# Four more three-pass down products, and the ratio row by DMA

## The chip, the cores and the metric

One core of a Trainium2 chip runs the whole program. The metric is the device time of one execution in microseconds; the time of a kernel is the median of its runs.

## What is computed

Eight sequences of 512 tokens, 128 features each, go through three stages: a token embedding with one attention block, a tower of four layers of linear attention with feed-forward, and a mixture of experts. The change lies in the last one, which the reference computes so:

```python
logits = jnp.einsum('btd,de->bte', x, Wg)
probs = jax.nn.softmax(logits, axis=-1)
top_p, _top_i = jax.lax.top_k(probs, K)            # K = 2
top_p = top_p / jnp.sum(top_p, axis=-1, keepdims=True)
b2_sum = jnp.sum(b2, axis=0)
out = jnp.zeros_like(x)
for i in range(K):
    w_in = x * top_p[..., i:i + 1]
    h = jax.nn.gelu(jnp.einsum('btd,edf->ebtf', w_in, W1) + b1[:, None, None, :], approximate=False)
    out = out + jnp.einsum('ebtf,efd->btd', h, W2) + b2_sum
```

Every token goes through all 8 experts (128 to 512 to 128 features) twice, once scaled by each of its two gate probabilities. Input and output are float32.

## The kernel before, in words

The expert stage begins at about 731 us and takes the sequences one after the other. A sequence is 32 units: 8 experts times 4 blocks of 128 hidden features. For each unit u:

- TensorE makes the up product (128x128 weights, 512 columns) into one of four PSUM banks, in three passes (`up`, L1515 to L1517): the weights and the input are each held as a high part, rounded to float32r, and a low part, and the passes are high by high, high by low, low by high.
- VectorE multiplies it by the ratio row into `z2`, names `hT` in the rows (`second`, L998). The input is scaled by the first probability; the second probability over the first is the ratio, one number per token, and `rb` holds the ratios of a sequence as a row in all 128 partitions. `rb` has two halves that take turns.
- ScalarE applies Gelu with bias to the bank in place (L1222) and to `z2` (L1223).
- VectorE adds the two into the hidden tile of the unit, one of four (`kT`, `qT`; L1017).
- TensorE adds the down product of the hidden tile to one PSUM bank that collects all 32 units. For the 20 units in `WHOLE` this is one float32 matmul (L1552; the profile shows it as two records, "x2"). For the 12 in `SPLIT` it is three float32r passes (`down_split`, L1530 to L1532).

For a unit in `SPLIT`, GpSimd makes the parts of the hidden tile (`split_hidden`): the high part by a multiplication with one into a float32r tile (L568), then the low part as the difference (L571). There are two buffers of each, and the split product of unit u is issued two units later (`SPLIT_LAG`). VectorE waits for the low part of unit u - 4 before it overwrites that hidden tile.

The order on every engine is written out by hand as a loop over the units. TensorE runs three units ahead with the up products: its turn for unit u is up product u + 3 (from unit 29 on, that of the next sequence), the split product of unit u - 2 if there is one, and the whole product of u if it is whole.

Between the units stands the gate of the next sequence, at units that `AT` and `GATE_AT` name: the sum h + x (GpSimd, at the end of the sequence before), statistics (VectorE, unit 2), normalisation (GpSimd, unit 1), transposes (TensorE, 8), logits (TensorE, 12), top two and their gap (VectorE, 15), ratio = e to the gap (GpSimd, 15, `gate_ratio`), first probability (VectorE, 18), scaled input (GpSimd, 17, `gate_input`, L556), its transposes (TensorE, 21), its high part (ScalarE, 24) and low part (VectorE, 26). The ratio row is made behind those transposes (`input_transposes`, L1507): four matmuls with the ratio column, broadcast, as weights and the identity as the moving tile, into a PSUM bank, which ScalarE copies to `rb` (L1212, unit 25). The result of the sequence before is biased (ScalarE, 1), transposed (TensorE, 3), added (VectorE, 6) and stored by SP.

The split weights of the down products, `w_dn`, are loaded in four parts during the tower's four layers and split there by GpSimd (L358, L361).

Of the kernel before, what the change touches and what calls it, by code (L numbers as in the profile page):

```python
# [7 lines left out]
P = 128  # L8
B = 8
# [26 lines left out]
AT = dict(result_T=3, result=6, stats=2, gate_T=8, transposed=11, logits=12, top=15, share=18, input_T=21,  # L36
          input_hi=24, ratios=25, input_lo=26)
GATE_AT = dict(norm=1, ratio=15, input=17)

SPLIT = [u for u in range(E * J) if u % 2 and u not in (3, 5, 19, E * J - 1)]
WHOLE = [u for u in range(E * J) if u not in SPLIT]
SPLIT_LAG = 2
DN_COLS = -(-len(SPLIT) // LAYERS) * P

# [19 lines left out]
def build(nc, ids, emb, pos, consts, tok_w, tok_rows, attn_w, attn_bo, ffn_w, moe_up, moe_dn, moe_down, moe_c, out):  # L66
# [7 lines left out]
    with ctx:  # L74
        def sb(name, shape, dt=F32):
            return ctx.enter_context(nc.sbuf_tensor(name, shape, dt))

        def sem(name):
            return ctx.enter_context(nc.semaphore(name))
# [95 lines left out]
        gx, xs, gT = n[0], nrm[0], nrm[1][:, :, :].rearrange("p t d -> p (t d)")  # L175
        HB = [i % 2 for i in range(len(SPLIT))]
        z2 = [hT[i] for i in range(2)]
        g2 = [pr[1][0], pr[1][1]]
        hid_hi = [sb(f"hid_hi{i}", [P, S], F32R) for i in range(2)]
        hid_lo = [sb(f"hid_lo{i}", [P, S], F32R) for i in range(2)]  # L180
        hid = [kT[0], kT[1], qT[0], qT[1]]

        ps = ctx.enter_context(nc.psum_tensor("ps", [P, 8, 512], F32))

        def bank(i):
            return ps[:, i, :]
# [43 lines left out]
        gden_ready, p1_ready = sem("gden_ready"), sem("p1_ready")  # L230
        x1_hi_ready, x1_ready, rb_ready, moe_hi_ready, moe_split = (
            sem(k) for k in ("x1_hi_ready", "x1_ready", "rb_ready", "moe_hi_ready", "moe_split"))

        hid_hi_ready, hid_split, hid_used = sem("hid_hi_ready"), sem("hid_split"), sem("hid_used")
        mz_ps, mz2_ready, mg_ready, mh_ready, my_ps, myT_ready, myT_ps, out_ready = (
# [14 lines left out]
        def turn(b):  # L250

            return bass.ds((b % 2) * S, S)
# [17 lines left out]
        def _(sp):  # L270
# [31 lines left out]
            sp.dma_start(w_f[:, :], ffn_w[LAYERS]).then_inc(d_f, 16)  # L302
            with sp.Fori(0, B) as b:
                sp.wait_ge(out_ready, b + 1)
                sp.dma_start(out[bass.ds(b, 1)].rearrange("b (t p) d -> p (b t) d", p=P),
                             h_tok[:, bass.ds(b * T, T), :]).then_inc(d_out, 16)
            sp.wait_ge(d_out, 16 * B)


        @block.gpsimd  # L310
        def _(pool):
# [235 lines left out]

            def gate_ratio(stp, b):

                pool.wait_ge(gap_ready, b + 1)  # L550
                stp.done(pool.tensor_tensor(ratio[:, :], e_t[:, :], gap[:, :], ALU.pow))
                pool.tensor_tensor(gden[:, :], ratio[:, :], one_t[:, :], ALU.add).then_inc(gden_ready, 1)
# [8 lines left out]
            def split_hidden(b, i, wait_used):  # L561

                at = b * len(SPLIT) + i
                pool.wait_ge(mh_ready, b * (E * J) + (SPLIT[i] + 1))
                if wait_used:
                    pool.wait_ge(hid_used, at - 1)
                src = hid[SPLIT[i] % 4][:, :]
                pool.tensor_tensor(hid_hi[HB[i]][:, :], src, one_t[:, 0:1].broadcast_to([P, S]), ALU.mult  # L568
                                   ).then_inc(hid_hi_ready, 1)
                pool.wait_ge(hid_hi_ready, at + 1)  # L570
                pool.tensor_tensor(hid_lo[HB[i]][:, :], src, hid_hi[HB[i]][:, :].bitcast(F32), ALU.subtract  # L571
                                   ).then_inc(hid_split, 1)

            def experts(b, first=False, last=False):

                if not last:
                    stp = gate_steps(b + 1)
                    gate_sum(b + 1)
                for i, u in enumerate(SPLIT):
                    split_hidden(b, i, i >= 2 or not first)  # L580
                    if not last:
                        if u == GATE_AT["norm"]:
                            gate_norm(stp, b + 1)
                        if u == GATE_AT["ratio"]:
                            gate_ratio(stp, b + 1)
                        if u == GATE_AT["input"]:
                            gate_input(b + 1)
                if not last:
                    stp.close()
# [6 lines left out]
            gate_norm(stp, 0)  # L596
            gate_ratio(stp, 0)
            gate_input(0)
# [10 lines left out]
        def _(dve):  # L609
# [395 lines left out]
            def experts(b, first=False, last=False):  # L1005
                for u in range(E * J):
                    if u + 1 < E * J:
                        second(b, u + 1)
                    elif not last:
                        dve.wait_ge(rb_ready, b + 2)  # L1010
                        second(b + 1, 0)
# [19 lines left out]
            input_lo(0)  # L1031
            dve.wait_ge(rb_ready, 1)
            second(0, 0)
# [8 lines left out]
        def _(act):  # L1042
# [168 lines left out]
            def ratios(b):  # L1211
                act.activation(rb[:, turn(b)], bank(GLB), ACT.Copy).then_inc(rb_ready, 1)  # L1212

            def out_bias(b):
                act.wait_ge(my_ps, b + 1)
                act.activation(yT[0][:, :], bank(MYB), ACT.Identity, bias=b2_twice[:, 0:1]).then_inc(myT_ready, 1)  # L1216

            def experts(b, first=False, last=False):
                for u in range(E * J):
                    act.wait_ge(mz2_ready, b * (E * J) + (u + 1))  # L1220
                    b1 = c_moe[:, E + u:E + u + 1]
                    act.activation(bank(MZB[u % 4]), bank(MZB[u % 4]), ACT.Gelu, bias=b1)  # L1222
                    act.activation(g2[u % 2][:, :], z2[u % 2][:, :], ACT.Gelu, bias=b1).then_inc(mg_ready, 1)  # L1223
                    if u == 1 and not first:
                        out_bias(b - 1)
                    if not last:
                        if u == AT["transposed"]:
                            gate_transposed(b + 1)
                        if u == AT["input_hi"]:
                            input_hi(b + 1)  # L1230
                        if u == AT["ratios"]:
                            ratios(b + 1)

# [11 lines left out]
        def _(pe):  # L1245
# [255 lines left out]

            def input_transposes(b):

                pe.wait_ge(xs_ready, b + 1)
                transposes(pe, GTB, lambda t: xs[:, t, :])
                for t in range(T):
                    ins = pe.matmul(bank(GLB)[:, t * P:(t + 1) * P], ratio[:, t:t + 1].broadcast_to([P, P]), ident,  # L1507
                                    start=True, stop=True)
                ins.then_inc(xs_ps, 1)
# [54 lines left out]

            input_transposes(0)
            pe.wait_ge(d_down, 16)
# [77 lines left out]
```

## Time and profile before

| what | value |
|---|---|
| median of 3 runs | 1145.09 us (1144.57 to 1146.99) |
| profiled execution | 1147.19 us, span 1145.4 us |
| granted TensorE clock, mean | 0.987 |
| PE busy | 1051.7 us (92%) |
| DVE busy | 871.3 us (76%) |
| ACT busy | 722.7 us (63%) |
| POOL busy | 657.4 us (57%) |

PE is TensorE, DVE VectorE, ACT ScalarE, POOL GpSimd, SP the engine that issues DMAs. The shares are over the whole span; the expert stage is the last 36% of it. The times of a timeline are counted from the start of the span. Matmuls are pipelined: the time from one start to the next tells what a matmul costs, and the duration of one overlaps the next. The same holds, by some 0.1 us, for VectorE and ScalarE.

### The profile page before, as it was taken

What the parts mean: (1) busy time and instruction counts of PE and PEld (TensorE: products, weight loads), DVE (VectorE), ACT (ScalarE), POOL (GpSimd) and SP (SyncE); (2) the same over time, 40 slices, a digit from 0 to 9 for tenths busy, and PEclk for the clock granted to TensorE, in tenths of its full rate; (3) what the DMA queues carried; (4) which work ended last, traced back from release to release, by engine and by line L of the source; (5) the groups of instructions that cost most, each with busy time, mean ns of one, the idle gap of its engine ahead of it and who ended that gap; (6) DMA issues with size and microseconds to landing.
All of it is one profiled execution on the core that took longest, in us unless ns stands there. A gap on an engine that the chain in (4) does not pass through costs nothing.

```text
span 1145.4 us, 19566 instructions
## 1 busy us (share of the span) xinstructions
PE 1051.7 (92%) x5408; PEld 751.3 (66%) x5408; DVE 871.3 (76%) x2428; ACT 722.7 (63%) x1280; POOL 657.4 (57%) x961
## 2 busy tenths in 40 slices
PE   5998888698998899898998989899999999999998
PEld 3766655576667766776667756576767666676765
DVE  2777888888766886588757773488888888888886
ACT  2333555465565545655565645588888788888886
POOL 7633367775318642475318641477776767677755
PEclk9999999799999999999999999999999999999999
DMA  5100000000000010000000000000000000000000
GB/s 169 36 0 0 0 1 19 1 0 12 26 19 1 0 38 0 20 0 12 25 19 1 0 1 0 1 1 10 1 9 0 9 0 9 6 3 9 0 10 9
DMA packets 9329, 13.74 MB, mean 12 GB/s; under 512 B 1344, under 2 KB 6848, under 8 KB 9152
## 3 DMA queue, kind: packets, MB, share of 16 engines
q1 hardware_dynamic: 8256, 11.08, 3.2%
q0 software_dynamic: 1024, 2.10, 0.7%
q8 instruction: 19, 0.31, 0.1%
q14 instruction: 30, 0.25, 0.1%
HBM read 11.08 MB, written 2.10 MB: 12 GB/s over the span
## 4 chain that ended last, share of the span: by engine, by line
PE 66%; DVE 15%; issue 9%; POOL 6%; ACT 2%; DVEq 0%; DMA 0%; POOLq 0%; ACTq 0%
PE ps L1552 12%; PE ps L1335 7%; PE ps L263 5%; PE ps L1515 5%; PE ps L1516 5%; PE ps L1517 5%; PE ps L1426 3%; PE ps L1385 2%; PE ps L1305 2%; PE ps L1306 2%; PE ps L1307 2%; PE ps L1531 2%; PE ps L1530 2%; PE ps L1532 2%; DVE st L618 2%
## 5 line engine op out<-in xcount | busy, mean ns | idle before, releaser
L1222 ACT ACTIVATE ps<-ps,c_moe 128x512 f32<-128x512 f32 x256 | 169.1, 661 | 61.5 <-DVE hT L998 59.9
L998 DVE TENSOR_TENSOR hT<-ps,rb 128x512 f32<-128x512 f32 x256 | 175.3, 685 | 38.2 <-PE ps L1517 32.6
L1223 ACT ACTIVATE pr<-hT,c_moe 128x512 f32<-128x512 f32 x256 | 182.8, 714 | 0.0
L1335 PE MATMUL ps<-g,w_f 128*128 128x512 f32 x320 | 164.3, 595 | 0.0
L1515 PE MATMUL ps<-x_hi,w_up_hi 128*128 (+1 forms) x256 | 157.8, 616 | 1.6 <-issue 1.6
L1107 ACT ACTIVATE g<-ps,w_f 128x512 f32<-128x512 f32 x160 | 108.2, 689 | 61.6 <-PE ps L1307 61.3
L319 POOL TENSOR_TENSOR st_ve<-st_var,eps_t 128x4 f32<-128x4 f32 x80 | 16.7, 209 | 196.8 <-DVE st_var L630 196.8
L458 POOL TENSOR_TENSOR cm<-cm 128x136 f32<-128x136 f32 x192 | 91.0, 474 | 64.9 <-DVE cm L863 51.4
L1305 PE MATMUL ps<-x_hi,w_hi 128*128 128x512 f32 x160 | 101.7, 636 | 12.6 <-DVE x_lo L649 12.6
L1516 PE MATMUL ps<-x_lo,w_up_hi 128*128 (+1 forms) x256 | 100.7, 393 | 0.0
L1517 PE MATMUL ps<-x_hi,w_up_lo 128*128 (+1 forms) x256 | 100.7, 393 | 0.0
L1017 DVE TENSOR_TENSOR kT<-ps,pr 128x512 f32<-128x512 f32 x128 | 87.8, 686 | 8.8 <-ACT pr L1223 6.9
L1017 DVE TENSOR_TENSOR qT<-ps,pr 128x512 f32<-128x512 f32 x128 | 87.7, 685 | 8.8 <-ACT pr L1223 7.2
L568 POOL TENSOR_TENSOR hid_hi<-kT,one_t 128x512 fp32r<-128x512 f32 x56 | 58.3, 1041 | 62.4 <-DVE kT L1017 62.4
L815 DVE TENSOR_TENSOR x<-ps,x 128x512 f32 (+1 forms) x64 | 44.0, 688 | 62.8 <-PE ps L263 51.1
L1552 PE MATMUL ps<-qT,w_down 128*128 128x512 f32 x176 | 90.0, 593 | 0.1
L1552 PE MATMUL ps<-kT,w_down 128*128 128x512 f32 x144 | 74.3, 597 | 1.9 <-ACT yT L1216 1.0
L571 POOL TENSOR_TENSOR hid_lo<-kT,hid_hi 128x512 fp32r<-128x512 f32 x56 | 73.0, 1304 | 4.4
L1515 PEld LDWEIGHTS ps<-x_hi,w_up_hi 128*128 128x128 f32 x256 | 48.4, 189 | 38.9 <-issue 34.5
L1065 ACT ACTIVATE hT<-ps,w_f 128x512 f32<-128x512 f32 x40 | 31.0, 778 | 66.2 <-PE ps L263 66.1
L263 PEld LDWEIGHTS ps<-con,n 128*128 128x128 f32 x352 | 43.0, 145 | 45.4 <-issue 41.3
L1516 PEld LDWEIGHTS ps<-x_lo,w_up_hi 128*128 128x128 f32 x256 | 48.4, 189 | 36.5 <-issue 32.6
(164 smaller groups left out, 2619.7 us busy)
## 6 DMA issues: line engine op xcount, KB each, us to landing
w_f<-ffn_w SPq DMA_DIRECT2D x5, 515.5 KB, 3.3
w_up<-moe_up SPq DMA_DIRECT2D x4, 512.0 KB, 3.6
out<-h_tok SPq DMA_DIRECT2D x8, 256.0 KB, 2.3
w_down<-moe_down SPq DMA_DIRECT2D x1, 1280.0 KB, 10.3
w_la<-attn_w SPq DMA_DIRECT2D x4, 257.0 KB, 2.7
w_dn<-moe_dn SPq DMA_DIRECT2D x4, 192.0 KB, 4.1
x<-emb,idx POOLq DMA_INDIRECT x32, 2.6
pos_sb<-pos SPq DMA_DIRECT2D x1, 256.0 KB, 2.9
```

The costliest lines, as they stand in the source:

```text
L263: last = pe.transpose(bank(dst)[:, t * P:(t + 1) * P], src_tile(t), ident)
L998: dve.tensor_tensor(z2[u % 2][:, :], bank(MZB[u % 4]), rb[:, turn(b)], ALU.mult).then_inc(mz2_ready, 1)
L1017: dve.tensor_tensor(hid[u % 4][:, :], bank(MZB[u % 4]), g2[u % 2][:, :], ALU.add).then_inc(mh_ready, 1)
L1107: act.activation(g[u % 4][:, :], bank(ZB[u % 4]), ACT.Gelu, bias=w_f[:, c:c + 1]).then_inc(g_ready, 1)
L1222: act.activation(bank(MZB[u % 4]), bank(MZB[u % 4]), ACT.Gelu, bias=b1)
L1223: act.activation(g2[u % 2][:, :], z2[u % 2][:, :], ACT.Gelu, bias=b1).then_inc(mg_ready, 1)
L1305: pe.matmul(dst, w1_hi[:, w], h_hi[s], start=True, stop=False)
L1335: ins = pe.matmul(bank(YB[s]), w_f[:, FF + j * P:FF + (j + 1) * P], g[u % 4][:, :], start=(j == 0), stop=(j == J - 1))
L1515: pe.matmul(dst, w_up_hi[:, w], x1_hi[:, turn(b)], start=True, stop=False)
L1516: pe.matmul(dst, w_up_hi[:, w], x1_lo[:, turn(b)], start=False, stop=False)
L1517: pe.matmul(dst, w_up_lo[:, w], x1_hi[:, turn(b)], start=False, stop=True).then_inc(mz_ps, 1)
L1552: ins = pe.matmul(bank(MYB), w_down[:, w:w + P], hid[u % 4][:, :], start=(u == 0), stop=(u == E * J - 1))
```

## The change

Sixteen units are split, not 12, and the list is written out. The high part of five of them (10, 13, 19, 24, 28) is made by ScalarE, as a copy into the float32r tile right behind the Gelus of the next unit, and GpSimd makes only the low part. The buffers of the parts are four, the split product is issued three units after its unit, and the gate input moves from unit 17 to unit 18. From the second sequence on, the ratio row is no longer made by matmuls and a copy: when GpSimd has made the ratio, SP stores it to a row in DRAM (512 single elements), waits, and loads the row into all partitions of `rb`. The first sequence's row is made as before. SP's loop over the stores is written out with the rows between. Fewer whole weights and more split weights are loaded.

```diff
-          input_hi=24, ratios=25, input_lo=26)
-GATE_AT = dict(norm=1, ratio=15, input=17)
-SPLIT = [u for u in range(E * J) if u % 2 and u not in (3, 5, 19, E * J - 1)]
+          input_hi=24, input_lo=26)
+GATE_AT = dict(norm=1, ratio=15, input=18)
+SPLIT = [1, 7, 9, 10, 12, 13, 15, 18, 19, 21, 22, 23, 24, 26, 27, 28]
 WHOLE = [u for u in range(E * J) if u not in SPLIT]
-SPLIT_LAG = 2
+ACT_HI = [10, 13, 19, 24, 28]
+SPLIT_LAG = 3
+RING = 4
...
-        HB = [i % 2 for i in range(len(SPLIT))]
+        HB = [i % RING for i in range(len(SPLIT))]
...
+        ratio_rows = nc.dram_tensor("ratio_rows", (S,), F32, kind="Internal").ap()
...
-            with sp.Fori(0, B) as b:
+            def ratio_row(b, first=False):
+                sp.wait_ge(gden_ready, b + 1)
+                sp.dma_start(ratio_rows.rearrange("(t p) -> p t", p=P), ratio[:, :],
+                             allow_slow_non_contiguous=True).then_inc(rb_row, 16)
+                sp.wait_ge(rb_row, b * 16)
+                if not first:
+                    sp.wait_ge(mz2_ready, (b - 1) * (E * J))
+                sp.dma_start(rb[:, turn(b)], ratio_rows.partition_broadcast(P)).then_inc(rb_ready, 16)
+                sp.wait_ge(rb_ready, b * 16)
...
+            ratio_row(1, True)
+            for b in range(B - 2):
+                store(b)
+                ratio_row(b + 2)
+            store(B - 2)
+            store(B - 1)
...
                 pool.wait_ge(gap_ready, b + 1)
+                if later:
+                    pool.wait_ge(rb_row, (b - 1) * 16)
                 stp.done(pool.tensor_tensor(ratio[:, :], e_t[:, :], gap[:, :], ALU.pow))
...
+                u = SPLIT[i]
+                src = hid[u % 4][:, :]
                 if wait_used:
-                    pool.wait_ge(hid_used, at - 1)
+                    pool.wait_ge(hid_used, b * len(SPLIT) + (i - RING + 1))
+                if u in ACT_HI:
+                    pool.wait_ge(act_hi_ready, b * len(ACT_HI) + (ACT_HI.index(u) + 1))
+                else:
+                    own = len(SPLIT) - len(ACT_HI)
+                    pool.wait_ge(mh_ready, b * (E * J) + (u + 1))
+                    pool.tensor_tensor(hid_hi[HB[i]][:, :], src, one_t[:, 0:1].broadcast_to([P, S]), ALU.mult
+                                       ).then_inc(hid_hi_ready, 1)
+                    pool.wait_ge(hid_hi_ready, b * own + (i + 1 - sum(a < u for a in ACT_HI)))
                 pool.tensor_tensor(hid_lo[HB[i]][:, :], src, hid_hi[HB[i]][:, :].bitcast(F32), ALU.subtract
                                    ).then_inc(hid_split, 1)
...
-                        dve.wait_ge(rb_ready, b + 2)
+                        dve.wait_ge(rb_ready, (b + 1) * 16)
...
+            def round_hidden(b, u, first):
+                i = SPLIT.index(u)
+                act.wait_ge(mh_ready, b * (E * J) + (u + 1))
+                if i >= RING or not first:
+                    act.wait_ge(hid_used, b * len(SPLIT) + (i - RING + 1))
+                act.activation(hid_hi[HB[i]][:, :], hid[u % 4][:, :], ACT.Copy).then_inc(act_hi_ready, 1)
...
                     act.activation(g2[u % 2][:, :], z2[u % 2][:, :], ACT.Gelu, bias=b1).then_inc(mg_ready, 1)
+                    if u - 1 in ACT_HI:
+                        round_hidden(b, u - 1, first)
...
-                        if u == AT["ratios"]:
-                            ratios(b + 1)
...
-            def input_transposes(b):
+            def input_transposes(b, first=False):
                 pe.wait_ge(xs_ready, b + 1)
-                transposes(pe, GTB, lambda t: xs[:, t, :])
-                for t in range(T):
-                    ins = pe.matmul(bank(GLB)[:, t * P:(t + 1) * P], ratio[:, t:t + 1].broadcast_to([P, P]), ident,
-                                    start=True, stop=True)
+                ins = transposes(pe, GTB, lambda t: xs[:, t, :])
+                if first:
+                    for t in range(T):
+                        ins = pe.matmul(bank(GLB)[:, t * P:(t + 1) * P], ratio[:, t:t + 1].broadcast_to([P, P]), ident,
+                                        start=True, stop=True)
                 ins.then_inc(xs_ps, 1)
```

## Rows read from the trace of the kernel before

**Rows 1.** Busy time per engine, one sequence: start:end, us, busy (x instructions), clock, DMA

```profile
939.70:991.00 51.30, 51.14 (x202) 35.25 (x201) 44.29 (x78) 42.60 (x69) 36.62 (x42) 1.00 0.02 5
```

**Rows 2.** Timeline of TensorE, units 9 and 10: start us, us, engine line

```profile
954.47 0.40 PE L1530 MATMUL ps<-hid_hi,w_dn_hi 128*128 128x512 f32 x1
...
955.17 0.39 PE L1515 MATMUL ps<-x_hi,w_up_hi 128*128 x1
...
955.86 1.02 PE L1552 MATMUL ps<-qT,w_down 128*128 128x512 f32 x2
...
957.41 0.39 PE L1530 MATMUL ps<-hid_hi,w_dn_hi 128*128 128x512 f32 x1
```

**Rows 3.** Timeline of TensorE: transposes alone, then transposes with ratio products

```profile
945.96 0.60 PE L263 MATMUL ps<-con,yT 128*128 128x128 f32 x4
...
946.32 0.47 PE L1515 MATMUL ps<-x_hi,w_up_hi 128*128 x1
...
973.87 0.60 PE L263 MATMUL ps<-con,nrm 128*128 128x128 f32 x4
...
974.30 1.06 PE L1507 MATMUL ps<-con,ratio 128*128 128x128 f32 x8
...
975.12 0.47 PE L1515 MATMUL ps<-x_hi,w_up_hi 128*128 x1
```

**Rows 4.** Timeline of GpSimd, unit 17 and the gate input

```profile
966.68 1.04 POOL L568 TENSOR_TENSOR hid_hi<-kT,one_t 128x512 fp32r<-128x512 f32 x1 [0.18 <-DVE kT L1017]
...
967.80 1.30 POOL L571 TENSOR_TENSOR hid_lo<-kT,hid_hi 128x512 fp32r<-128x512 f32 x1
...
969.05 1.04 POOL L556 TENSOR_TENSOR nrm<-n,p 128x512 f32<-128x512 f32 x1
```

**Rows 5.** Timeline of VectorE and TensorE at unit 18

```profile
967.11 0.68 DVE L1017 TENSOR_TENSOR qT<-ps,pr 128x512 f32<-128x512 f32 x1
...
967.82 0.39 PE L1515 MATMUL ps<-x_hi,w_up_hi 128*128 x1
```

**Rows 6.** Timeline of ScalarE: a Gelu pair starts, ratio copy, next Gelu

```profile
976.81 0.66 ACT L1222 ACTIVATE ps<-ps,c_moe 128x512 f32<-128x512 f32 x1 [0.23 <-DVE hT L998]
...
978.01 0.59 ACT L1212 ACTIVATE rb<-ps 128x512 f32 x1
...
978.49 0.66 ACT L1222 ACTIVATE ps<-ps,c_moe 128x512 f32<-128x512 f32 x1
```

**Rows 7.** Groups of instructions, one sequence: names, count, busy us, mean ns, idle before

```profile
L1223 ACT ACTIVATE pr<-hT,c_moe 128x512 f32<-128x512 f32 x32 | 22.8, 714 | 0.0
...
L1222 ACT ACTIVATE ps<-ps,c_moe 128x512 f32<-128x512 f32 x32 | 21.1, 660 | 7.8 <-DVE hT L998 7.7
```

**Rows 8.** Timelines of GpSimd, VectorE, TensorE: ratio made, first unit after

```profile
966.29 0.20 POOL L552 TENSOR_TENSOR gden<-ratio,one_t 128x4 f32<-128x4 f32 x1
...
986.56 0.69 DVE L998 TENSOR_TENSOR hT<-ps,rb 128x512 f32<-128x512 f32 x1
...
988.64 0.68 DVE L1017 TENSOR_TENSOR kT<-ps,pr 128x512 f32<-128x512 f32 x1
...
991.78 0.69 PE L1552 MATMUL ps<-kT,w_down 128*128 128x512 f32 x1 [0.16 <-ACT yT L1216]
```

**Rows 9.** DMA issues: what, queue, count, KB each, median us to landing

```profile
out<-h_tok SPq DMA_DIRECT2D x8, 256.0 KB, 2.3
...
w_down<-moe_down SPq DMA_DIRECT2D x1, 1280.0 KB, 10.3
...
rows<-tok_rows SPq DMA_DIRECT2D x1, 192.0 KB, 3.3
```

**Rows 10.** Timeline of GpSimd, weight splitting in the first layer

```profile
289.99 1.02 POOL L361 TENSOR_TENSOR w_dn_lo<-w_dn,w_dn_hi 128x384 fp32r<-128x384 f32 x1
...
292.38 0.20 POOL L319 TENSOR_TENSOR st_ve<-st_var,eps_t 128x4 f32<-128x4 f32 x1 [1.38 <-DVE st_var L630]
```

**Rows 11.** Timeline of VectorE, last hidden tile of the program

```profile
1138.15 0.69 DVE L1017 TENSOR_TENSOR qT<-ps,pr 128x512 f32<-128x512 f32 x1 [0.77 <-ACT pr L1223]
```

More of the change, by code:

```diff
@@ L175, in build @@
         gx, xs, gT = n[0], nrm[0], nrm[1][:, :, :].rearrange("p t d -> p (t d)")
-        HB = [i % 2 for i in range(len(SPLIT))]
+        HB = [i % RING for i in range(len(SPLIT))]
         z2 = [hT[i] for i in range(2)]
         g2 = [pr[1][0], pr[1][1]]
-        hid_hi = [sb(f"hid_hi{i}", [P, S], F32R) for i in range(2)]
-        hid_lo = [sb(f"hid_lo{i}", [P, S], F32R) for i in range(2)]
+        hid_hi = [sb(f"hid_hi{i}", [P, S], F32R) for i in range(RING)]
+        hid_lo = [sb(f"hid_lo{i}", [P, S], F32R) for i in range(RING)]
         hid = [kT[0], kT[1], qT[0], qT[1]]
+        ratio_rows = nc.dram_tensor("ratio_rows", (S,), F32, kind="Internal").ap()
         ps = ctx.enter_context(nc.psum_tensor("ps", [P, 8, 512], F32))
@@ L230, in build @@
         gden_ready, p1_ready = sem("gden_ready"), sem("p1_ready")
-        x1_hi_ready, x1_ready, rb_ready, moe_hi_ready, moe_split = (
-            sem(k) for k in ("x1_hi_ready", "x1_ready", "rb_ready", "moe_hi_ready", "moe_split"))
-        hid_hi_ready, hid_split, hid_used = sem("hid_hi_ready"), sem("hid_split"), sem("hid_used")
+        rb_first, rb_row, x1_hi_ready, x1_ready, rb_ready, moe_hi_ready, moe_split = (
+            sem(k) for k in ("rb_first", "rb_row", "x1_hi_ready", "x1_ready", "rb_ready", "moe_hi_ready", "moe_split"))
+        hid_hi_ready, act_hi_ready, hid_split, hid_used = (
+            sem(k) for k in ("hid_hi_ready", "act_hi_ready", "hid_split", "hid_used"))
         mz_ps, mz2_ready, mg_ready, mh_ready, my_ps, myT_ready, myT_ps, out_ready = (
@@ L302, in _, with store @@
             sp.dma_start(w_f[:, :], ffn_w[LAYERS]).then_inc(d_f, 16)
-            with sp.Fori(0, B) as b:
+            def ratio_row(b, first=False):
[7 more added lines that the diff above has]
+                sp.wait_ge(rb_ready, b * 16)
+            def store(b):
                 sp.wait_ge(out_ready, b + 1)
@@ L546, in gate_norm, with gate_ratio @@
                 pool.tensor_tensor(gx[:, :, :], xs[:, :, :], spread(st_nb[0]), ALU.add).then_inc(gx_ready, 1)
-            def gate_ratio(stp, b):
+            def gate_ratio(stp, b, later=True):
                 pool.wait_ge(gap_ready, b + 1)
+                if later:
+                    pool.wait_ge(rb_row, (b - 1) * 16)
                 stp.done(pool.tensor_tensor(ratio[:, :], e_t[:, :], gap[:, :], ALU.pow))
@@ L561, in split_hidden @@
             def split_hidden(b, i, wait_used):
-                at = b * len(SPLIT) + i
-                pool.wait_ge(mh_ready, b * (E * J) + (SPLIT[i] + 1))
+                u = SPLIT[i]
+                src = hid[u % 4][:, :]
                 if wait_used:
-                    pool.wait_ge(hid_used, at - 1)
[L567 to L570, printed above, removed]
+                    pool.wait_ge(hid_used, b * len(SPLIT) + (i - RING + 1))
[7 more added lines that the diff above has]
+                    pool.wait_ge(hid_hi_ready, b * own + (i + 1 - sum(a < u for a in ACT_HI)))
                 pool.tensor_tensor(hid_lo[HB[i]][:, :], src, hid_hi[HB[i]][:, :].bitcast(F32), ALU.subtract
@@ L579, in experts @@
                 for i, u in enumerate(SPLIT):
-                    split_hidden(b, i, i >= 2 or not first)
+                    split_hidden(b, i, i >= RING or not first)
                     if not last:
@@ L584, in experts @@
                         if u == GATE_AT["ratio"]:
-                            gate_ratio(stp, b + 1)
+                            gate_ratio(stp, b + 1, not first)
                         if u == GATE_AT["input"]:
@@ L596, in _ @@
             gate_norm(stp, 0)
-            gate_ratio(stp, 0)
+            gate_ratio(stp, 0, False)
             gate_input(0)
@@ L1031, in _ @@
             input_lo(0)
-            dve.wait_ge(rb_ready, 1)
+            dve.wait_ge(rb_first, 1)
             second(0, 0)
@@ L1211, in ratios @@
             def ratios(b):
-                act.activation(rb[:, turn(b)], bank(GLB), ACT.Copy).then_inc(rb_ready, 1)
+                act.activation(rb[:, turn(b)], bank(GLB), ACT.Copy).then_inc(rb_first, 1)
             def out_bias(b):
@@ L1563, in experts @@
                 ins.then_inc(my_ps, 1)
-            input_transposes(0)
+            input_transposes(0, True)
             pe.wait_ge(d_down, 16)
```

## The prediction

> **What bounds the kernel now.** I read the page first, for the length of the stages, then the busy time per sequence in the last stage, then the timelines of the engines inside one sequence. The change touches only the expert stage, from about 731 us to the end: eight sequences, the middle ones 51.30 us each. In such a sequence TensorE is busy 51.14 of 51.30 us at full granted clock, VectorE 44.3, ScalarE 42.6, GpSimd 36.6 [rows 1]. TensorE waits there for no more than that difference, so its work is the bound, and what is taken from it is gained, until another engine's result is late. The reader should see in the timeline that the pieces of TensorE follow each other without a gap. A split down product takes 0.70 us (954.47 to 955.17) and an up product 0.69 (955.17 to 955.86); a whole product and the up product behind it take 1.55 (955.86 to 957.41) [rows 2]. So a whole product is 1.55 - 0.69 = 0.86. Check: 32 up x 0.70 + 20 whole x 0.86 + 12 split x 0.70 = 48.0, and the transposes, logits and ratio products are the rest.
>
> **The change, part by part.**
>
> *Four more split products.* Each saves 0.86 - 0.70 = 0.16 us of TensorE, 0.64 per sequence, in all eight.
>
> *Ratio products gone.* The four transposes with the four ratio products behind them take 973.87 to 975.12 = 1.25 us; four transposes alone 945.96 to 946.32 = 0.36 [rows 3]. So 0.89 per sequence. They are issued for the next sequence, in sequences 0 to 6: seven times. Sequence 0's own row stays as it was.
>
> TensorE therefore loses 1.53 us in each of the first seven sequences and 0.64 in the last.
>
> *GpSimd.* Now a split is a high part and a low part: 1.12 from the start of one to the other and 1.25 until the next instruction starts, 2.37 together [rows 4]. Before: 12 x 2.37 = 28.4 per sequence. After: 11 x 2.37 + 5 x 1.25 = 32.3, 3.9 more, while it now idles 14.7. On the sum it is hidden; locally it isn't plainly so, because nine of the 16 splits stand in units 18 to 28. I walk that stretch. Let t0 be the start of TensorE's turn for unit 18. TensorE's turns (up 0.70, split of three units before 0.70, whole 0.86, transposes 0.36) are for units 18 to 28: 1.40, 0.70, 1.56, 1.76, 1.40, 0.70, 1.40, 2.26, 1.40, 1.40, 0.70 = 14.68. The split product of unit 26 is then due one up product later, at t0 + 15.38, that of 27 at t0 + 17.64, that of 28 at t0 + 19.90. GpSimd gets hidden 18 when VectorE has written it, which in the kernel before was at 967.79, as the turn of unit 18 began (967.82) [rows 5]. From t0 on, with hidden 18 at t0, it needs 18: 2.37, the gate input 1.04, 19: 1.25, 21, 22, 23: 7.11, 24: 1.25, 26: 2.37, so its 26 is done at t0 + 15.39, 27 at t0 + 17.76, 28 at t0 + 19.01. Allowing some 0.12 for the two hand-overs, 26 would be 0.13 late, 27 then 0.11 more, 28 in time: 0.24 us of wait per sequence. If hidden 18 comes 0.24 earlier there is none. It should come earlier: units 15 to 17 now take 1.40 + 2.26 + 1.56 = 5.22 on TensorE instead of 1.40 + 1.56 + 1.40 = 4.36, so the chain of VectorE and ScalarE has 0.86 more to recover from the gate's top-two work in unit 15. On the other hand ScalarE has no lead to give in this stretch (next part). I take 0.20 per sequence; the ends are 0 and 0.33, and a GpSimd that falls further behind is a rival. The ring of four and the lag of three are what gives the room: the buffer asked for is the one used four splits earlier, and units 29 to 31 hold no split, 6.8 us in which GpSimd catches up before the sum for the next sequence.
>
> *ScalarE.* Five roundings come, one copy of the ratio row goes. No row shows a copy of a 128x512 tile from SBUF. The copy from PSUM takes 0.59, and 0.48 to the next start [rows 6]; the Gelu from SBUF takes 0.714 against 0.660 from PSUM [rows 7], so I take 0.48 + 0.05 = 0.53, with 0.48 and 0.71 as the ends. Per sequence 5 x 0.53 - 0.48 = 2.2 more on 42.6, hidden in about 50. Locally: a Gelu pair takes 1.20 (976.81 to 978.01), so units 18 to 28 are 11 x 1.20 + 2 x 0.53 + 0.48 (the copy of the next input) = 14.7, just TensorE's 14.68. So here the lead of the hidden tiles must not shrink; at 0.71 it would shrink by 0.36. Behind a waiting rounding are the next Gelus and with them everything, but the hidden tile it waits for is made while the next Gelu pair runs, and its buffer was released four splits earlier.
>
> *The ratio row by DMA.* It must lie in SBUF when VectorE multiplies the first unit of the next sequence, at 986.56; the ratio is there at 966.49: 20.07 us [rows 8]. Two DMAs follow each other. No row shows a store of 512 single elements; a store of 256 KB takes 2.3 us to land, a broadcast to 128 partitions 3.3, the longest load of the kernel 10.3 [rows 9]. I take 2.3 + 3.3 = 5.6, with 20.6 as the far end. Hidden, then. SP has the output store of the sequence before ahead of it (unit 6) and nothing urgent behind. The added wait of GpSimd (the row of the sequence before is stored) was met a whole sequence earlier; behind it stand the gate input and the later splits. The Trainium skill, "DMA: Bandwidth & Descriptors" (Specifications), has a rule against such a store: under 512 bytes a transfer is done as read-modify-write. Its section "Anatomy of one DMA" gives about 2 us of fixed cost for a DMA, so an estimate of some 4 us for the pair without that penalty; no run so far shows the penalty, and it is the reason named for the slower rival below, whose chance I take from the rows alone.
>
> *Weights.* The split weights per layer are 512 columns instead of 384, so their splitting on GpSimd grows from 1.02 to about 1.30 for the low part, as a low part of 512 columns takes [rows 4], and by less for the high; behind it GpSimd idles 1.38 us in the first layer before its next work, and no less in the later ones [rows 10]. Nothing; without that idle time it would be 3 x 0.3.
>
> *The last sequence.* No gate work slows TensorE there: split 26 is due at t0 + 14.32, 27 at 15.88, 28 at 17.44 (the same turns without transposes and without the next sequence's up products), and GpSimd, without the gate input and with the same 0.12, has 26 at 14.47, 27 at 16.84, 28 at 18.09: about 1.0 us of wait. Against it stand 0.64 saved, and the 0.8 us for which VectorE stood waiting for ScalarE before the last hidden tile, on which TensorE's last product hangs [rows 11]; more work now stands after the last up product (3 x 1.56 = 4.68 instead of 3.98) and covers that. I count the last sequence as zero, between -0.6 and +0.6.
>
> **Sum.** 7 x (1.53 - 0.20) = 9.3 us. The profiled execution took 1147.19 us (span 1145.4 and 1.8 around it) and would take 1137.9; it lies 2.1 above the median of 1145.09 of the runs shown, so the median should be 1135.8.
>
> **Rivals.**
>
> *GpSimd becomes the bound in units 18 to 28.* For it: its queue there has no idle time in the walk above, and TensorE's due times lie within 0.3 us of it. Against it: it only delays once per sequence, by what is missing, and catches up in units 29 to 31. With 0.33 to 1.3 us per sequence (hidden 18 up to 1 us later than the start of its turn) the gain is 8.4 to 1.6: 1136.7 to 1143.5.
>
> *ScalarE's roundings are late.* At 0.71 and all five on the path: 5 x 0.18 = 0.9 per sequence, a gain of 9.3 - 6.3 = 3.0: 1142.1; half of it 1138.9. Against it: only two or three of the five stand in the dense stretch.
>
> *The freed time is taken by the chain of product, Gelu and sum.* VectorE and ScalarE are then what each unit waits for, and TensorE idles for what it saved. For it: hidden 18 comes only one up product ahead of its whole product now [rows 5]. Against: after the change they still idle some 5 us per sequence (49.8 less VectorE's 44.3 and ScalarE's 44.8). 1143 to 1147.
>
> *Slower: the ratio row lands late.* One place, VectorE's wait before the first unit of a sequence, with the whole chain behind it. The first hidden tile is written at 989.32 and read at 991.78 [rows 8], a lead of 2.46, so it decides from 20.07 + 2.46 = 22.5 us. Each us beyond costs 7; the gain of 9.3 is gone at 23.8, and at 26 the time is 1145.1 + 7 x 3.5 - 9.3 = 1160.3. Against it: it needs more than the two longest landings of the trace together.
>
> **How the numbers follow.** Forecast (waits of 0 to 0.33, the last sequence within 0.6: 1133.8 to 1137.3) 0.58; GpSimd 0.24; ScalarE 0.06; the chain 0.06; late row 0.06. No change means within 0.2%, 2.3 us, about what a measurement of this kernel can tell. Faster: forecast, GpSimd but 0.01, ScalarE, and a fifth of the chain: 0.88. Within: the rest of the chain and that 0.01: 0.06. Slower: the late row, 0.06. The range 1133.0 to 1142.0 holds the forecast, most of the GpSimd and ScalarE cases: 0.83.
>
> **What would show it.** The middle sequences should be 49.8 to 50.1 us (51.30 less 1.53, and up to 0.33 of wait), TensorE without ratio products and with 16 split and 16 whole products; waits of the split products of 26 and 27 for the low part should sum to under 0.33 per sequence, about 1 in the last. The copies of ScalarE should follow at about 0.53. VectorE should not wait for the DMA. I am wrong if a sequence is longer than 50.5, and the wait before that longest piece says which rival it was.

## The result, and the profile after

The changed kernel takes 1141.83 us (median of 11 runs, 1140.59 to 1144.46) against 1146.26 for the kernel before beside it: 4.4 us less by the medians, and a ratio of 0.9964 [0.9953, 0.9974], which is 4.1 us. A second set of runs (e9 below) gives 0.9967 [0.9954, 0.9980]. The forecast was 9.3 us less: the sign came out, and less than half of the size.

The busy time per stretch shows where it lies. The stretches are one middle sequence and the last one, each from one start of the biased result (ScalarE's `yT`) to the next; the columns are those of [rows 1].

```profile
938.35:988.57 50.22, 49.94 (x197) 34.94 (x196) 43.64 (x78) 43.87 (x72) 40.48 (x46) 1.00 0.05 10
...
1089.02:1136.49 47.47, 46.37 (x171) 31.01 (x169) 38.52 (x60) 40.63 (x67) 31.94 (x27) 1.00 0.02 6
```

The same of the kernel before, the last sequence:

```profile
1093.54:1140.36 46.82, 46.70 (x167) 30.44 (x165) 39.02 (x60) 39.05 (x61) 27.98 (x24) 1.00 0.02 6
```

A middle sequence fell by 1.06 us to 50.23 (forecast 49.97). The last one grew by 0.65: TensorE's work fell there too, 46.70 to 46.37, but it now idles 1.1.

TensorE's timeline of the kernel after (start, duration, instruction, and in brackets the idle time before it and what ended it), at one place of the first layer, at the first up products, around unit 29 and in the last sequence:

```profile
292.70 0.50 PE L1341 MATMUL ps<-x_hi,w_hi 128*128 128x512 f32 x1 [1.04 <-DVE x_lo L678]
...
733.33 0.76 PE L1552 MATMUL ps<-x_hi,w_up_hi 128*128 128x512 f32 x1 [1.63 <-issue]
733.89 0.63 PE L1553 MATMUL ps<-x_lo,w_up_hi 128*128 128x512 f32 x1
734.31 0.63 PE L1554 MATMUL ps<-x_hi,w_up_lo 128*128 128x512 f32 x1
734.74 0.63 PE L1552 MATMUL ps<-x_hi,w_up_hi 128*128 128x512 f32 x1
...
981.00 0.40 PE L1554 MATMUL ps<-x_hi,w_up_lo 128*128 x1
981.52 0.49 PE L1552 MATMUL ps<-x_hi,w_up_hi 128*128 x1
...
982.31 0.39 PE L1567 MATMUL ps<-hid_hi,w_dn_hi 128*128 128x512 f32 x1
...
984.55 0.40 PE L1567 MATMUL ps<-hid_hi,w_dn_hi 128*128 128x512 f32 x1
...
1130.79 0.47 PE L1567 MATMUL ps<-hid_hi,w_dn_hi 128*128 128x512 f32 x1 [0.51 <-DVE kT L1046]
...
1133.07 0.51 PE L1567 MATMUL ps<-hid_hi,w_dn_hi 128*128 128x512 f32 x1 [0.48 <-POOL hid_lo L600]
```

Pass follows pass at 0.23 us. The exceptions are the reading: 0.52 from 981.00 to 981.52, so 0.29 of wait in every middle sequence; the two split products of the last sequence that wait for a low part (of units 26 and 27); and passes at 0.43 behind 733.33, where the granted clock is at its lower level.

VectorE of the kernel after, in the first layer and around unit 28 (answers to [rows 5]; `x_lo` at L1021 is the low part of the next sequence's input):

```profile
288.96 2.24 DVE L676 CAST x_hi<-hT 128x512 fp32r<-128x512 f32 x1 [0.56 <-ACT hT L1094]
291.24 1.41 DVE L678 TENSOR_TENSOR x_lo<-hT,x_hi 128x512 fp32r<-128x512 f32 x1
...
977.92 0.68 DVE L1021 TENSOR_TENSOR x_lo<-ps,x_hi 128x512 f32 x1
978.52 0.68 DVE L1027 TENSOR_TENSOR hT<-ps,rb 128x512 f32<-128x512 f32 x1
...
980.64 0.69 DVE L1046 TENSOR_TENSOR kT<-ps,pr 128x512 f32<-128x512 f32 x1 [0.24 <-ACT pr L1259]
```

ScalarE of the kernel after, a rounding copy and the Gelu behind it, and the Gelu of unit 28 (answers to [rows 6]):

```profile
968.11 0.62 ACT L1252 ACTIVATE hid_hi<-qT 128x512 fp32r<-128x512 f32 x1
968.63 0.65 ACT L1258 ACTIVATE ps<-ps,c_moe 128x512 f32<-128x512 f32 x1
...
979.24 0.66 ACT L1258 ACTIVATE ps<-ps,c_moe 128x512 f32<-128x512 f32 x1 [0.83 <-DVE hT L1027]
```

GpSimd of the kernel after, in the first layer, then the low parts of units 26 and 27 in a middle sequence and in the last one (answers to [rows 4, 10]):

```profile
290.88 1.22 POOL L381 TENSOR_TENSOR w_dn_hi<-w_dn,one_t 128x512 fp32r<-128x512 f32 x1
...
980.48 1.31 POOL L600 TENSOR_TENSOR hid_lo<-qT,hid_hi 128x512 fp32r<-128x512 f32 x1
...
982.86 1.30 POOL L600 TENSOR_TENSOR hid_lo<-qT,hid_hi 128x512 fp32r<-128x512 f32 x1
...
1129.35 1.30 POOL L600 TENSOR_TENSOR hid_lo<-qT,hid_hi 128x512 fp32r<-128x512 f32 x1
...
1131.72 1.29 POOL L600 TENSOR_TENSOR hid_lo<-qT,hid_hi 128x512 fp32r<-128x512 f32 x1
```

And the DMA issues of the kernel after, with the median us to landing (answers to [rows 9]):

```profile
out<-h_tok SPq DMA_DIRECT2D x8, 256.0 KB, 2.3
rb<-ratio_rows SPq DMA_DIRECT2D x7, 256.0 KB, 4.7
...
ratio_rows<-ratio SPq DMA_DIRECT2D x7, 2.0 KB, 8.1
```

The profiled executions differ by 4.1 us in span. Cut at the same events, that is: up to the low part of the first layer's input (`x_lo`) +2.46, layers 1 to 4 +0.12, from there to the first biased result (785.80 and 787.61 us) -0.77, six middle sequences -6.33, the last +0.65, the tail -0.23. The first term is in code that both kernels share; e9 and e10 are about that.

### The profile page after: what moved, and what is told of

Same layout as the page of the kernel before. It is cut to its first block, busy times and chain, and to the rows that moved or that the text cites. A ratio compares the mean times of both kernels' runs of the same rounds, so it can differ in the third digit from the quotient of the medians.

```text
span 1141.3 us, 19727 instructions
## 1 busy us (share of the span) xinstructions
PE 1047.0 (92%) x5384; PEld 752.3 (66%) x5384; DVE 866.3 (76%) x2428; ACT 733.5 (64%) x1313; POOL 688.2 (60%) x985
## 3 DMA queue, kind: packets, MB, share of 16 engines
q0 software_dynamic: 1024, 2.10, 0.7%
## 4 chain that ended last, share of the span: by engine, by line
PE 55%; DVE 15%; issue 15%; POOL 10%; ACT 5%; POOLq 1%; DMA 0%; DVEq 0%; ACTq 0%
PE ps L1589 9%; PE ps L1371 5%; PE ps L267 5%; PE ps L1552 4%; PE ps L1553 4%; PE ps L1554 4%; POOL cm L481 2%; PE ps L1421 2%; PE ps L1567 2%; PE ps L1568 2%; PE ps L1569 2%; POOL rstd L343 2%; PE ps L1462 2%; PE ps L1341 2%; PE ps L1342 2%
## 5 line engine op out<-in xcount | busy, mean ns | idle before, releaser
L1552 PE MATMUL ps<-x_hi,w_up_hi 128*128 (+1 forms) x256 | 149.6, 584 | 2.5 <-issue 1.6
L600 POOL TENSOR_TENSOR hid_lo<-qT,hid_hi 128x512 fp32r<-128x512 f32 x72 | 93.9, 1304 | 4.7
L597 POOL TENSOR_TENSOR hid_hi<-qT,one_t 128x512 fp32r<-128x512 f32 x56 | 58.4, 1043 | 33.6 <-DVE qT L1046 33.6
L267 PE MATMUL ps<-con,n 128*128 128x128 f32 x352 | 55.7, 284 | 15.4 <-DVE n L710 13.8
```

Source lines behind the costliest of these rows:

```text
L267: last = pe.transpose(bank(dst)[:, t * P:(t + 1) * P], src_tile(t), ident)
L1552: pe.matmul(dst, w_up_hi[:, w], x1_hi[:, turn(b)], start=True, stop=False)
```

## The experiments

Each theory is tested by one part of the change, done alone or undone. Sequence lengths are read from the timelines, ratios are to the kernel before.

**e1: the ratio row alone.** The kernel before with the row by DMA; 12 splits, lag 2, ring of two.

```diff
+ACT_HI = []
+RING = 2
...
-            with sp.Fori(0, B) as b:
+            ratio_row(1, True)
+            for b in range(B - 2):
+                store(b)
+                ratio_row(b + 2)
...
```

> The kernel before with the ratio row by DMA alone: 12 splits, lag 2, ring of two as before. Theory A (the parts add; the row's gain is TensorE's 0.89 us in seven sequences): a middle sequence of 51.29 - 0.90 = 50.39 us, no wait of VectorE for the row, the whole 6.3 us faster, ratio 0.9945. Rival B (something of the row's way gives back about 2 us, in the clock or in the DMAs): 4.3 us faster, ratio 0.9963.

Measured: 1140.08 us, 0.9940 [0.9926, 0.9953], 6.9 us less; a middle sequence 50.39, 0.89 less than before. The row alone is worth more than the whole change. A middle sequence of e1, columns as above:

```profile
934.45:984.84 50.39, 50.23 (x193) 34.35 (x192) 44.20 (x78) 42.01 (x68) 36.59 (x43) 1.00 0.04 10
```

**e2: the splits alone.** The changed kernel, with ratio products and their copy as before.

```diff
-          input_hi=24, input_lo=26)
+          input_hi=24, ratios=25, input_lo=26)
...
```

> The changed kernel with the ratio row made by matmuls and copy in every sequence, as before: only the 16 splits, five high parts by ScalarE, ring of four, larger weight parts. Theory A: a middle sequence gains 0.46 by the splits and loses 0.29 to a wait for hidden 28, 51.1 us; the last sequence is 0.65 longer, the tower 0.85 longer (weights): +0.3 us in all, ratio 1.0003. Rival, the step as predicted (0.64 less 0.20 per sequence, the last and the weights at zero): 3.1 us faster, ratio 0.9973.

Measured: 1148.08 us, 1.0011 [1.0002, 1.0020]; a middle sequence 51.06, 0.22 less than before, the last 47.43, 0.61 more. The four splits gain nothing: the 7 x 0.22 = 1.5 us that they save are spent in the last sequence (0.61) and in the layers (0.84, e3). A middle sequence of e2:

```profile
940.63:991.69 51.06, 50.87 (x205) 35.88 (x204) 43.76 (x78) 44.36 (x73) 40.40 (x46) 1.00 0.02 5
```

**e3: the longer weight parts alone.** The kernel before; each layer loads and splits 512 columns, of which 384 are used as before.

```diff
-DN_COLS = -(-len(SPLIT) // LAYERS) * P
+DN_COLS = 4 * P
```

> The kernel before with weight parts of 512 columns instead of 384 in each of the four layers (the added columns are zeros and not used). Theory A (GpSimd's longer high part holds up VectorE's low part of the layer input, 1.20 to 1.41 us, and with it TensorE, in each layer): 4 x 0.21 = 0.85 us slower, ratio 1.0007, and VectorE's low part of 1.41 in the trace. Rival (as predicted, hidden in GpSimd's idle 1.38 us): VectorE's low part stays at 1.20, ratio 1.0000. The times alone hardly tell these apart; the trace does.

Measured: 1148.49 us, 1.0014 [1.0005, 1.0024], 1.6 us more. VectorE's `x_lo` and GpSimd's `w_dn_hi` in the first layer, of the kernel before:

```profile
288.78 1.20 DVE L649 TENSOR_TENSOR x_lo<-hT,x_hi 128x512 fp32r<-128x512 f32 x1
```

```profile
288.42 1.01 POOL L358 TENSOR_TENSOR w_dn_hi<-w_dn,one_t 128x384 fp32r<-128x384 f32 x1
```

and of e3:

```profile
288.63 1.41 DVE L649 TENSOR_TENSOR x_lo<-hT,x_hi 128x512 fp32r<-128x512 f32 x1
```

```profile
288.28 1.22 POOL L358 TENSOR_TENSOR w_dn_hi<-w_dn,one_t 128x512 fp32r<-128x512 f32 x1
```

GpSimd's instruction became 0.21 longer and VectorE's by the same 0.21. In both, `x_lo` ends 0.54 to 0.55 us after GpSimd's instruction (289.43 and 289.98; 289.50 and 290.04), and TensorE's next product stands behind it. In all four layers `x_lo` takes 1.20 before and 1.41 here, so 0.84 us of the 1.6 is this hold-up. The rival that the weights cost nothing falls. In the profiles the rest lies between the `x_lo` of layers 2 and 3, 131.98 us for 130.59, where the granted clock from 470 to 490 us is 0.83 for 0.91. In e2 it is the same, 131.97 us at 0.83. This need not be the weights: the changed kernel, which has the same parts, takes 130.32 at 1.00, and e7 and e12 below, one kernel, take 131.37 at 0.83 and 129.81 at 1.00.

**e4: the weights late.** The changed kernel with 256 columns per layer; the other 1024 are split at the start of the expert stage, while GpSimd waits for the first hidden tile.

```diff
-DN_COLS = -(-len(SPLIT) // LAYERS) * P
+DN_COLS = 2 * P
+DN_LATE = 8 * P
...
+                if first:
+                    late = slice(LAYERS * DN_COLS, LAYERS * DN_COLS + DN_LATE)
+                    pool.wait_ge(d_up, LAYERS * 32 + 16)
+                    split(w_dn_hi[:, late], w_dn_lo[:, late], w_up[:, :], moe_hi_ready, 2 * LAYERS + 1, moe_split)
...
```

> The changed kernel with the split weights in parts of 256 columns in the four layers and the last 1024 columns loaded and split when the expert stage starts, where GpSimd idles 8 us. Theory A: the 0.85 us of the tower come back and some more, since the parts are smaller than the 384 columns of before: 0.9 to 2 us faster than the changed kernel, ratio to the kernel before 0.9948 to 0.9957. Rival (the weight parts cost nothing): as the changed kernel, 0.9964.

Measured: 1139.22 us, 0.9930 [0.9917, 0.9944], 3.9 us less than the changed kernel by the ratios. `x_lo` takes 0.98 in every layer, and from the `x_lo` of layer 1 to that of layer 2 it is 128.62 us, against 129.04 in the changed kernel and 128.85 before: 0.43 per layer, the difference of 1.41 and 0.98. Four layers are 1.7. The profiles show another 1.45 from the last layer's `x_lo` to the first biased result, 106.83 us for 108.28; there, from 720 to 745 us, the granted clock is 1.00 for 0.86.

**e5: the low part of the next input one unit later.** e4, with VectorE's `x_lo` at unit 27.

```diff
-          input_hi=24, input_lo=26)
+          input_hi=24, input_lo=27)
```

> The kernel with the late weights (the run before this group), with VectorE's low part of the next input after unit 27 instead of 26. Theory A (TensorE's 0.29 us wait in unit 29, for hidden 28, comes from VectorE's low part of the input standing between sum 26 and the product of unit 28): hidden 28 comes 0.6 us earlier, the wait is gone, a sequence takes 49.95 us instead of 50.24, 2 us less in seven. Rival (ScalarE's copies in units 24 to 26 alone set it): hidden 28 stays late, 50.24.

Measured: 1138.22 us, 0.9929 [0.9916, 0.9942]. The busy time of a middle sequence of e5, columns as above:

```profile
935.32:985.28 49.96, 49.81 (x197) 34.82 (x196) 43.64 (x78) 43.97 (x73) 40.48 (x45) 1.00 0.05 11
```

50.24 in e4 became 49.96 to 50.02, and the pass at unit 29 follows at 0.23. The wait of 0.29 was VectorE's order, not GpSimd. In the ratios the 7 x 0.26 = 1.8 us do not show (0.9930 and 0.9929, intervals of 0.0013 each way). But the mean granted clock of e5's runs spreads from 0.981 to 0.988; its two runs at 0.988 took 1137.3 us, where e4's, on another chip and at 0.987 to 0.988, took 1138.9 to 1141.1.

**e6: more roundings by ScalarE in the last sequence.** e4, with units 22 and 27 added there.

```diff
+ACT_LAST = [10, 13, 19, 22, 24, 27, 28]
...
-                    if u - 1 in ACT_HI:
+                    if u - 1 in (ACT_LAST if last else ACT_HI):
...
```

> The kernel with the late weights, and in the last sequence alone ScalarE makes seven high parts (22 and 27 too). Theory A (GpSimd's queue holds up the split products of 26, 27 and 28 there, some 2.3 us against 1.0 predicted): the last sequence falls from 47.44 to about 46.3 us. Rival (the last sequence is bound by ScalarE's and VectorE's chain to hidden 31): it stays or grows by up to 1.0, the two added copies.

Measured: 1140.41 us, 0.9943 [0.9929, 0.9958]. The last sequence of e6:

```profile
1088.68:1135.53 46.85, 46.32 (x171) 31.06 (x169) 38.61 (x60) 41.42 (x68) 29.94 (x25) 1.00 0.02 6
```

46.85 for 47.44: TensorE waits for no low part any more. It got 0.59 of the 1.1 that was expected, since it now waits for the last hidden tiles themselves: 0.58 ahead of one whole product, 0.11 ahead of the next, and 0.1 within each. The time doesn't show it: its runs lie at 1138.1 to 1138.7 with a mean granted clock of 0.987 to 0.988 and at 1142.2 to 1142.7 with 0.982.

**e7: all three together.** e5 and e6, and all of `w_dn` split at the start of the expert stage.

> All together: both edits above, and all the split weights of the down products split at the start of the expert stage, none in the tower's layers. Theory A: VectorE's low part in each layer falls from 0.98 to about 0.7 us, 4 x 0.28 = 1.1 us; with 2.0 of the sequences and 1.1 of the last 4.2 us under the kernel with the late weights, ratio to the kernel before 0.9893. GpSimd has 8.3 us idle and needs 8.8 for the splitting, so the first split comes half a us later, which its lag of three units covers. Rival (another chain takes over): 0.992 to 0.993.

Measured: 1137.29 us, 0.9913 [0.9898, 0.9927], between the two expectations; 49.98 and 46.89 per sequence. VectorE of e7 in the first layer:

```profile
288.90 2.25 DVE L683 CAST x_hi<-hT 128x512 fp32r<-128x512 f32 x1 [0.55 <-ACT hT L1101]
291.18 0.69 DVE L685 TENSOR_TENSOR x_lo<-hT,x_hi 128x512 fp32r<-128x512 f32 x1
```

With no `w_dn` in the layers `x_lo` is down to 0.69. The cast is still held up, beside GpSimd's low part of `w_up` (2.37 us, 288.50 to 290.87).

**e8: TensorE kept at work around the first input transposes.** The changed kernel with 8 and 6 matmuls whose result is overwritten.

```diff
+            keep_busy(8)
             input_transposes(0, True)
+            keep_busy(6)
```

> The changed kernel with eight throwaway matmuls before the first transposes of the expert stage and six behind them, into a PSUM bank that is not in use (two stretches of some 2 us in which TensorE waited). Theory A (the low clock, 0.50 from about 731 to 737 us, follows TensorE's idle time there and costs the first up products about 2 us): no low clock there, first up product to the first biased result 54.3 to about 53, 1 to 2 us faster than the changed kernel. Rival (the low clock comes from something else, or costs nothing that the chain of VectorE and ScalarE does not hide): the same 54.3.

Measured: 1140.87 us, 0.9954 [0.9941, 0.9967]. The busy time from 733 to 737 us of the changed kernel, and then of e8 (the third column from the right is the granted clock):

```profile
733.00:737.00 4.00, 3.67 (x9) 2.93 (x10) 1.50 (x3) 1.23 (x3) 0.00 (x0) 0.50 0.02 4
```

```profile
733.00:737.00 4.00, 3.19 (x12) 1.96 (x12) 3.26 (x6) 3.26 (x6) 0.13 (x1) 1.00 0.00 0
```

The lower level (0.50, 1.2 GHz) is gone from the first up products. From the first of them to the first biased result it takes 53.58 us for 54.28, 0.7 less where about 1.3 was expected, and the time is 1.1 us lower by the ratios, within their intervals.

**e9 and e10: the changed kernel and the kernel before, unaltered, once more.**

> The changed kernel once more, unaltered, for a second profile. Open is why its profile reaches the first layer's weight splitting 2.46 us later than the kernel before (291.24 against 288.78 us), where both run the same code. Theory A (chance of the granted clock: the other profiles reach this point between 287.5 and 291.9 us in no order by their change): this profile reaches it at a point of its own, anywhere in that span, and the parts that the change made come out again: 0.2 us more per layer (129.04 between the splits of layers 1 and 2), 50.23 per middle sequence, 47.47 for the last. Rival (the change delays the start, for instance by its loads): again 290.5 to 292. Ratio to the kernel before about 0.996 under both.

> The kernel before once more, unaltered, for a second profile. Theory A: the first layer's weight splitting is reached anywhere between 287.5 and 291.9 us; 128.85 between layers 1 and 2, 51.29 per middle sequence, 46.82 for the last. Rival (the start of the changed kernel is later by itself): 288 to 289.5 again. Ratio 1.000.

Measured: 1142.40 us, 0.9967 [0.9954, 0.9980], and 1146.84 us, 0.9998 [0.9989, 1.0007]. The first layer's `x_lo` starts at 289.62 and 289.01, 0.61 apart and not 2.46: that term did not come again in its size (see the sum, below). The parts that the change made come again: 129.05 and 128.82 between the layers, 50.23 and 51.29 per middle sequence, 47.44 and 46.83 for the last. These two profiles are 5.8 us apart.

**e11 and e12: the low part of the up weights in eight pieces.** e11 is e7 with that edit, e12 is e7 unaltered on the same chip.

```diff
-                pool.tensor_tensor(lo, w, hi.bitcast(F32), ALU.subtract).then_inc(done, 1)
+                n = w.shape[1]
+                for c in range(0, n, n // pieces):
+                    part = slice(c, c + n // pieces)
+                    ins = pool.tensor_tensor(lo[:, part], w[:, part], hi[:, part].bitcast(F32), ALU.subtract)
+                ins.then_inc(done, 1)
...
```

> Kernel e7 with the low part of the up weights made by GpSimd in eight pieces of 128 columns. In e7 VectorE's rounding of the layer input (CAST x_hi) takes 2.25 us beside the low part of 1024 columns (2.37 us, 288.50 to 290.87), against 0.43 with GpSimd idle, and TensorE then waits 0.33 us for x_lo. Theory A (VectorE is held until GpSimd's instruction ends, so short instructions hold it shortly): the cast takes 0.5 to 1.2, the wait is gone, 0.3 us per layer or 1.3 in all less than e7 beside it. Rival (VectorE is held as long as GpSimd has work of this kind queued, whatever its pieces): the cast still takes 2.2 or more; same time as e7.

> Kernel e7 once more, unaltered, beside e11 on the same chip. Ratio to the kernel before 0.990 to 0.993, 49.98 us per middle sequence, 46.89 for the last.

Measured: e11 1133.44 us, 0.9888 [0.9874, 0.9901]; e12 1137.23 us, 0.9915 [0.9896, 0.9933]. GpSimd and then VectorE of e11 in the first layer:

```profile
285.87 4.00 POOL L389 TENSOR_TENSOR w_up_lo<-w_up,w_up_hi 128x128 fp32r<-128x128 f32 x8
```

```profile
286.28 0.74 DVE L687 CAST x_hi<-hT 128x512 fp32r<-128x512 f32 x1 [0.56 <-ACT hT L1105]
287.05 0.83 DVE L689 TENSOR_TENSOR x_lo<-hT,x_hi 128x512 fp32r<-128x512 f32 x1
```

GpSimd takes longer in sum (4.00 for 2.37), VectorE gets through between the pieces, the cast in 0.74 for 2.25. VectorE is held by the instruction that runs, not by the queue. Layer to layer it is 127.40, 129.10 and 127.27 us against 128.42, 129.81 and 127.98 in e12: 0.7 to 1.0 each where 0.3 was expected. Of this, 0.57 is seen at TensorE (288.38 to 288.74 for 291.00 to 291.93 in e7, from the transposes to the next product); the rest isn't attributed. e11 is the best version of all, 13.4 us below the kernel before and 9 below the changed one. Its median is 3.8 us below that of e12, but e12's six runs spread from 1133.0 us (granted clock 0.991) to 1139.1 (0.985); the layer lengths are the firmer measure.

## Why the prediction was wrong, step by step

*The bound.* Right in the middle sequences: TensorE is busy 49.94 of 50.22 us, and but for one wait of 0.29 (below) what was taken from it was gained.

*Ratio products, 0.89 per sequence.* Right: 0.89 in e1.

*Four conversions, 0.64 per sequence.* Somewhat too high: e5, with the wait gone, is 0.41 below e1 (50.39 less 49.98, the mean of six sequences). A split product still takes 0.70 and a whole one 0.86. The passes follow each other at 0.2323 on the mean of four sequences where they took 0.2315 before (0.2322 and 0.2318 in e9 and e10), which over 144 passes is about 0.1; the other 0.1 is not attributed. Over seven sequences the step missed by 1.6 us.

*GpSimd, 0.20 of wait at split products 26 and 27.* The size was near, the place and cause wrong. The low parts end at 980.48 + 1.31 = 981.79 and 984.16, before the passes at 982.31 and 984.55. GpSimd had the hidden tile of unit 18 at 966.29, 0.35 ahead of the t0 of the walk counted back (982.31 - 0.29 - 15.38 = 966.64) and 0.22 ahead of the turn as the passes show it (967.21 - 0.70 = 966.51); the condition stated for no wait was 0.24. The wait of 0.29 is at up product 32, whose bank waits for the sum of unit 28: `x_lo` of the next input (977.92) stands in VectorE's queue ahead of the product of unit 28, ScalarE idles 0.83 for that (979.24), and hidden 28 is written at 980.64 + 0.69 = 981.33. The prediction walked GpSimd's and ScalarE's queues through the dense stretch and left out VectorE's. The rival of the chain named this kind of wait, but for every unit; it came at one.

*ScalarE's copies at 0.53.* Right: 0.52 (968.11 to 968.63).

*The row by DMA, 5.6 us.* Far off in size, right in effect: 8.1 + 4.7 = 12.8 of the 20.07 us that there were, and VectorE's waits from 785 us on name no DMA. The store of 2 KB took 8.1 us, where one of 256 KB takes 2.3. The rule of the Trainium skill that was cited against it ("DMA: Bandwidth & Descriptors", Specifications: transfers under 512 bytes are done as read-modify-write) points the way that the trace went, but no run separates that penalty from any other cost of 512 small pieces. The estimate of 4 us for the pair is a third of what was measured; its fixed cost is one that the Trainium skill ("DMA: Bandwidth & Descriptors", Anatomy of one DMA) gives for DMAs that GpSimd issues, and SP issues these.

*Weights, "nothing".* Wrong: 0.84 us. The step looked for idle time behind GpSimd's instruction [rows 10] and not at the engine beside it. In the trace of the kernel before, `x_lo` takes 1.20 us in the first sequence of a layer and 0.69 in the next (293.60); that was there to be read. Its length follows GpSimd's `w_dn_hi`: 0.69 with no columns (e7), 0.98 with 256 (e4), 1.20 with 384, 1.41 with 512. The Trainium skill says this in "SBUF — State Buffer", section "Who interferes with whom": VectorE and GpSimd share one pair of ports, an instruction of VectorE with two SBUF inputs contends with one of GpSimd that reads SBUF, casts can take the pair too, and whoever is first keeps it for its whole instruction. The runs agree, e11 above all.

*The last sequence, zero.* Wrong by 0.65, just beyond the stated end of 0.6. The mechanism was right, the term mis-sized: split products 26 and 27 wait for low parts. From the passes' starts the waits are 0.67 (1129.89 to 1130.79, less 0.23) and 1.04 (1131.57 to 1133.07, less 0.46), 1.7 for the 1.0 of the walk, and 0.64 was saved at most. The bracket of the first names VectorE's sum (hidden 29, done at 1130.73), which the next product needs; the low part of unit 26 is done at 1130.65, so without GpSimd that product would still have waited, as it does in e6.

*The sum.* The parts as measured: middle sequences and sequence 0 about 7 x -1.06 = -7.4, the last +0.65, the layers +0.84, the tail -0.2: -6.1, where -9.3 was forecast. So 3.2 us of the miss are steps above. The runs gave -4.4 and -4.5 by the medians and -4.1 and -3.8 by the ratios, so 1.6 to 2.3 us remain. The traces put most of them ahead of the first layer, in code that both kernels share: `x_lo` comes there 2.46 us later in one pair of profiles and 0.61 in the other, and the granted clock from 120 to 190 us, a mean over its two levels, is 0.93 in both profiles of the changed kernel and 0.98 in both of the kernel before. The busy time of that stretch, first in the kernel before and the changed one, then in e7 and e12, which are one kernel (the clock is again the third column from the right):

```profile
120.00:190.00 70.00, 61.03 (x251) 39.92 (x250) 60.30 (x232) 37.05 (x62) 35.67 (x63) 0.98 0.00 0
120.00:190.00 70.00, 61.59 (x243) 40.83 (x242) 57.63 (x229) 35.86 (x61) 33.32 (x62) 0.93 0.00 0
...
120.00:190.00 70.00, 61.57 (x244) 40.77 (x242) 57.59 (x229) 35.79 (x61) 33.49 (x62) 0.93 0.00 0
120.00:190.00 70.00, 61.05 (x252) 39.95 (x250) 60.29 (x231) 37.05 (x62) 35.65 (x63) 0.98 0.00 0
```

e7 reaches that `x_lo` at 291.18 us and e12 at 288.94. Over all profiles it comes at 289.62 to 291.88 where this clock is 0.93 and at 287.50 to 289.01 where it is 0.98 (e11, which shortens the cast ahead of it, has 0.95 and 287.05). So more time at the lower level in this stretch is the likeliest cause of what remains, and one kernel alone can differ by as much. No experiment set the clock there on purpose, and why it was 0.93 in both profiles of the changed kernel stays open. A second stretch at the lower level lies at the start of the expert stage; e8, which takes it away, is 1.1 to 1.5 us below the changed kernel. In the kernel before such a stretch lay over the input transposes and ratio products of sequence 0, and in its second profile over the first up products too, so the change alone doesn't put it there.

*The rivals.* GpSimd as the bound gave the time best (1136.7 to 1143.5), but by another mechanism: GpSimd was late in the last sequence alone. ScalarE late and the row late did not occur.

## What to carry to other kernels

When an instruction on GpSimd becomes longer, read what VectorE does in that time before calling it hidden: here an instruction of VectorE that took longer at one place than at another of the same shape was being held, and short pieces on GpSimd let it through. When work is moved to a dense stretch, walk the queue of every engine in it, also the one whose work isn't changed, and walk the last pass of the loop by itself.

## What the hardware showed that was not expected

- Storing 512 single elements, 2 KB in all, took 8.1 us to land (3.5 times the 2.3 of a store of 256 KB).
- VectorE's rounding of a 128x512 tile took 2.25 us beside a GpSimd instruction of 2.37, 0.74 beside pieces of about 0.5, and 0.42 to 0.43 with GpSimd idle or at work on 128x4 alone.
- Eight GpSimd instructions of 128x128 took 4.00 us, one of 128x1024 2.37, and with the eight a layer was 0.7 to 1.0 us shorter.
